# Adding the epsilon of two layer norms on GpSimd instead of VectorE in a graph-attention stage

## What was changed

VectorE no longer adds epsilon. The moments (mean and variance) of both norms lie in one buffer per slot, VectorE signals once when both are done, and GpSimd adds epsilon to both variances in one operation of 128x8 elements, waits for that, and takes the power as before. The wait of VectorE between the moments and the epsilon operation goes too.

```diff
+def layernorm_moments(dve, S, stats_done, g, rows, ln):
+    for j in range(TILES):
+        last = dve.bn_stats(ln.stats[:, j, :], rows[:, j * D:(j + 1) * D])
+    last.then_inc(stats_done, 1)
+    wait_alone(dve, S["passed"], stats_done, g + 1)
+    for j in range(TILES):
+        last = dve.bn_aggr(ln.moments[:, j, :], ln.stats[:, j, :])
+    return last
...
+        eps_tile = ctx.enter_context(nc.sbuf_tensor("att_eps", [P, 2, TILES], F32))
...
+        moments = sb("moments", [P, 2, TILES, 2])
+        for s in range(2):
+            ln1[s].moments, ln2[s].moments = moments[s][:, 0, :, :], moments[s][:, 1, :, :]
...
                 def step(i, u8):
                     u = u8 % 4
                     if not isinstance(i, int) or i >= 3:
+                        wait_alone(pool, S["passed"], S["moments"], i - 2)
+                        pool.tensor_tensor(spread[(u - 3) % 2][:, :, :], moments[(u - 3) % 2][:, :, :, 1], eps_tile[:, :, :], ALU.add)\
+                            .then_inc(S["spread"], 1)
                         wait_alone(pool, S["passed"], S["spread"], i - 2)
                         pool.tensor_tensor(root[(u - 3) % 2][:, :, :], spread[(u - 3) % 2][:, :, :], power[:, :, :], ALU.pow)\
                             .then_inc(S["root"], 1)
...
-                        last = layernorm_stats(dve, S, S["stats2"], S["moments2"], g, res[s], ln2[s], here[:, 1, :])
+                        last = layernorm_moments(dve, S, S["stats2"], g, res[s], ln2[s])
...
-                        last = layernorm_stats(dve, S, S["stats1"], S["moments1"], g, mixed[s], ln1[s], here[:, 0, :])
+                        last = layernorm_moments(dve, S, S["stats1"], g, mixed[s], ln1[s])
                     if last is None:
-                        last = dve.memset(here[:, 0, :], 1.0)
-                    last.then_inc(S["spread"], 1)
+                        last = dve.memset(moments[u % 2][:, 0, :, :], 1.0)
+                    last.then_inc(S["moments"], 1)
```

More of the change, by code:

```diff
@@ L1885, in attention_pass @@
                              "heads num_turned share skip_product skipT skipped own_back rden part logit z tanh gate keep rest gated "
-                             "mixed own_copied stats1 moments1 scale1 shift1 normed scaled_gamma affine negative plus residual "
-                             "stats2 moments2 scale2 shift2 x2_rows x2s_rows spread root filled",
+                             "mixed own_copied stats1 scale1 shift1 normed scaled_gamma affine negative plus residual "
+                             "stats2 scale2 shift2 x2_rows x2s_rows moments spread root filled",
                              "stored scaled_out", "gathered own_in mask_in cut_in")
@@ L1946, in _ @@
                 pool.memset(power[:, :, :], -0.5)
+                pool.memset(eps_tile[:, :, :], EPS)
                 for s in range(2):
-                    pool.memset(spread[s][:, :, :], 1.0)
+                    pool.memset(moments[s][:, :, :, :], 1.0)
                 pool.memset(highest[0][:, GROUP:GROUP + 1], FAR).then_inc(S["filled"], 1)
@@ L2148, in step @@
                 def step(i, u):
-                    here = spread[u % 2]
                     last = None
```

## The program it belongs to

```python
def _L1_gnn_ref(feat, src, dst, ...):
    q, k, v = ...                       # feat @ W + b, 4 heads of 32
    a = jnp.einsum('ehd,ehd->eh', q[src], k[dst]) / jnp.sqrt(jnp.float32(D))
    ...                                 # softmax over the edges of a node
    agg = jax.ops.segment_sum(sa[:, :, None] * v[src], dst, num_segments=n)
    g = jax.nn.sigmoid(jnp.concatenate([skip, rst, skip - rst], axis=-1) @ Wgate + bgate)
    rst = g * skip + (1.0 - g) * rst
    mu = jnp.mean(rst, axis=-1, keepdims=True)
    var = jnp.mean(jnp.square(rst - mu), axis=-1, keepdims=True)
    rst = (rst - mu) * jax.lax.rsqrt(var + LN_EPS) * gamma + beta
    return jnp.where(rst > 0, rst, prelu_a * rst)
...
x = _layernorm(x + _L1_gnn_ref(x, src, dst, ...), axis=-1)
```

## The kernel as it stood

| | before |
|---|---|
| time, median of 3 runs | 8519.11 us (8513.0 to 8523.49) |
| profiled execution: time, span | 8525.28 us, 8523.5 us |
| VectorE (DVE) busy, whole span | 6210.7 us, 73% |
| GpSimd (POOL) busy, whole span | 5715.5 us, 67% |
| attention stage, from its first memset to its last power | 3783.1 to 5434.4 us of the span |
| 4250 to 4650 us: PE, DVE, ACT, POOL busy | 284.43, 377.31, 246.91, 241.24 of 400 us |
| 4250 to 4650 us: granted TensorE clock | 0.79 |

### Its profile

The page is one execution under the profiler, slowest core; times in us unless marked ns, Lnnn a source line. Parts: engine busy times, 40 slices in busy tenths (PEclk is TensorE's granted clock), DMA queues, the critical chain, the costliest instruction groups (busy, mean ns, idle before and its releaser), DMA issues. The chain is left out here.

```text
span 8523.5 us, 139619 instructions
## 1 busy us (share of the span) xinstructions
PE 6946.4 (81%) x24163; PEld 3511.3 (41%) x24163; DVE 6210.7 (73%) x18847; ACT 4352.6 (51%) x9218; POOL 5715.5 (67%) x6316
## 2 busy tenths in 40 slices
PE   4899999899997999977776777699877789955554
PEld 1355554444443454435444444344322245522222
DVE  7444444477675888869999999788788878855555
ACT  0366665466665777765666666555433355510000
POOL 0677775877774777756666666687665566667777
PEclk8899999999998999987777777799855589965555
DMA  1587887455554555542222222487677678843332
GB/s 28 158 255 250 251 250 230 137 165 163 166 165 129 164 170 171 172 118 72 79 79 78 79 80 80 125 232 228 199 188 185 183 237 271 271 134 104 105 103 84
DMA packets 1346919, 1349.57 MB, mean 158 GB/s; under 512 B 310215, under 2 KB 958020, under 8 KB 1346764
## 3 DMA queue, kind: packets, MB, share of 16 engines
q1 hardware_dynamic: 1203420, 1110.74, 42.2%
q0 software_dynamic: 137984, 235.27, 11.7%
q10 hardware_dynamic: 5360, 1.99, 0.1%
HBM read 828.51 MB, written 528.35 MB: 159 GB/s over the span
## 5 line engine op out<-in xcount | busy, mean ns | idle before, releaser
L992 POOL DMA_INDIRECT conv_src_rows<-t_h,conv_at_src x784 | 822.7, 1049 | 260.3 <-issue 192.0
L1747 ACT ACTIVATE gcn_y<-bank 64x512 f32<-64x512 f32 (+1 forms) x392 | 232.8, 594 | 1367.4 <-PE bank L1684 1367.4
L1230 ACT ACTIVATE conv_phi<-bank,phi_b 128x512 f32<-128x512 f32 x588 | 402.6, 686 | 526.3 <-PE bank L1109 525.7
L1669 PE MATMUL bank<-ident,gcn_summed 128*128 128x128 f32 (+1 forms) x1568 | 336.2, 355 | 358.2 <-DVE gcn_summed L1789 351.4
L1108 PE MATMUL bank<-conv_srcT,w_src 128*128 128x512 f32 x1176 | 608.1, 599 | 5.2 <-ACT conv_srcT L1198 3.9
L1109 PE MATMUL bank<-conv_ownT,w_own 128*128 128x512 f32 x1176 | 604.7, 596 | 0.0
L1684 PE MATMUL bank<-gcn_degree,l_row 1*64 1x512 f32 (+1 forms) x784 | 589.4, 840 | 0.0
L1683 PE MATMUL bank<-gcn_agg,gcn_w 128*128 128x512 f32 (+2 forms) x784 | 581.1, 833 | 0.0
L1093 PE MATMUL bank<-conv_mean,psi_w 128*128 128x512 f32 x1176 | 555.3, 595 | 2.6 <-ACT conv_convT L1276 2.6
L1147 PE MATMUL bank<-conv_psi,psi_w 128*128 128x512 f32 x1176 | 553.5, 593 | 0.3 <-ACT conv_psi L1208 0.3
L1158 PE MATMUL bank<-conv_phi,phi_w 128*128 128x512 f32 x1176 | 553.7, 593 | 0.0
(11 more groups left out here) (350 smaller groups left out, 19488.0 us busy)
## 6 DMA issues: line engine op xcount, KB each, us to landing
conv_inv<-inv_count SPq DMA_DIRECT2D x294, 256.0 KB
t_h<-conv_rows SPq DMA_DIRECT2D x196, 256.0 KB, 4.6
t_h<-conv_n_h SPq DMA_DIRECT2D x196, 256.0 KB, 3.5
gcn_mask<-same_next SPq DMA_DIRECT2D x392, 128.0 KB
gcn_res_rows<-t_x SPq DMA_DIRECT2D x196, 256.0 KB, 2.9
conv_mask<-same_prev SPq DMA_DIRECT2D x196, 128.0 KB
conv_n_columns<-x_columns SPq DMA_DIRECT2D x98, 256.0 KB, 5.8
conv_n_rows<-x SPq DMA_DIRECT2D x98, 256.0 KB
```

What stands on the lines that cost most here:

```text
L992: pool.indirect_dma_start(rows_[:, j * D:(j + 1) * D], None, table[:, :], bass.IndirectOffsetOnAxis(ap=index[:, j:j + 1], axis=0))\
L1230: act.activation(phi[s][h][:, :], b_phi[h][:, :], ACT.Relu, bias=c.phi_b1[:, l, h:h + 1]).then_inc(S["phi_act"], 1)
```

## Forecast, written ahead of the run

The prediction took the step as a loop over ScalarE's and VectorE's work through TensorE's transposes, with VectorE late in one step of four: 98 / 4 x 0.40 = 9.8 us, so 8519 - 10 = 8509 us, range 8492 to 8526.

## Timing with the edit

Change in run time: -0.14%.

The changed kernel takes 8506.26 us (median of 20 runs, 8502.25 to 8514.9), the kernel before 8518.72 us (20 runs). The ratio is 0.9986, with a 95% interval of 0.9979 to 0.9992: a small gain, 12.5 us by the medians. The forecast was 8509 us.

A forecast was written before the change was run, and what follows sets the result against it.

The forecast's parts named there:

- VectorE was busy but not alone in limiting: Attention stage, 16.4 us step: VectorE's scan into att_ownT and ScalarE's copy into att_srcT both wait for TensorE's transposes.
- the gain lies in the one step in four where VectorE came late: Attention stage: scan starts 0.40 us after ScalarE's copy in one step of four; 98 / 4 x 0.40 = 9.8 us gained.
- VectorE would come about 1 us early: Ahead of the scan: without epsilon operations of 0.87 and 0.17 us, VectorE arrives about 1 us early, then waits for transposes.
- the wait in the long one might move to the addition that forms att_mixed: VectorE, ahead of the scan: the 0.87 us epsilon operation's wait during GpSimd's arithmetic may pass to the following addition.
- the idle time of GpSimd ahead of its power pays for the addition: GpSimd, ahead of the power: its 0.69 us wait for VectorE's epsilon operation should pay for the added addition.
- The way to a slower time: Behind the scan: att_gate waits for GpSimd's later power, some 0.3 us per step, about 8540 us; slower by over 0.2%: 0.11.

## Review

### Why the prediction was right, and where a step was off

**The main cause.** Moving the epsilon operations off VectorE freed about 1.6 us of it per step, and nearly all of that turned into a wait: ahead of its scan into att_ownT VectorE now stands idle for 1.3 to 1.7 us, until TensorE's transposes are done. Those wait for ScalarE, which goes through the application of both norms and a scaling before the copy that releases them, and the change does not touch that. With ScalarE's application and scaling for the second norm moved ahead of the first norm's, one step later, the same change was worth 153 us (8519.91 against 8366.66 us); with ScalarE as it is, 12.5 us.

**That VectorE was busy but not alone in limiting: right.** Before, the scan and ScalarE's copy into att_srcT, which wait for the same transposes, started within 0.01 us of each other in three steps of four, and VectorE's waits for the transposes ahead of the scan added up to 0.9 us from 3850 to 5400 us. Two paths of nearly the same length ended there, and a cut in one of them hardly shows. Each path was seen alone: VectorE's own work took 16.32 us per step where ScalarE's second norm was out of the way, and the path over ScalarE took 16.39 us where VectorE was relieved. Four statistics operations on VectorE of 0.86 us together, added to the changed kernel ahead of the scan, left its plain step at 16.39 us and shortened the wait to 0.87 us; behind the scan they lengthened the plain step to 17.2 us.

**That the gain lies in the one step in four where VectorE came late: right, but the sum came out partly by luck.** The forecast was 0.40 us in each of 98 / 4 = 24.5 passes of four steps, 9.8 us in all. VectorE's loop has 21 passes, with 20 turns between them; the steps ahead of it and behind it are written out. The late step is the one behind a turn, where VectorE stood idle for 0.47 us ahead of the first operation of the body, 9.7 us in the stage. Its scan came 0.38 to 0.49 us after ScalarE's copy and now comes 0.08 to 0.09 us after it. That the turn makes the step late is read from its place and size; where the turn grew to some 6 us, with the four statistics operations in the body, the scan of this step alone came 5.4 to 6.6 us late. A pass gained 0.48 us, spread over the late step and the one behind it, 9.2 us in the 19 passes measured. The stage as a whole is 12.0 us shorter; 2.7 us of that lie in its first 16 steps, which the forecast did not have and no run explains. Too many passes and too small a gain per pass nearly made up for each other.

**That VectorE would come about 1 us early: too small, with no effect on the time.** It was taken from the two operations alone, 0.87 and 0.17 us, with the guess that the wait in the long one might move to the addition that forms att_mixed. It did not move: that addition fell from 1.15 to 0.72 us as well. Before, it started 0.66 us into GpSimd's addition into att_aff, and GpSimd's next one, into att_plus, started inside it:

```profile
4503.14 1.26 POOL L1986 TENSOR_TENSOR att_aff<-att_gam,beta_row 128x512 f32<-128x512 f32 x1
...
4503.80 1.15 DVE L2272 TENSOR_TENSOR att_mixed<-att_rest,att_gated 128x512 f32<-128x512 f32 x1
...
4504.48 1.60 POOL L1991 TENSOR_TENSOR att_plus<-att_aff,att_x_rows 128x512 f32<-128x512 f32 x1
```

Now it starts 0.32 us ahead of the addition into att_aff, which grew from 1.26 to 1.51 us, and the one into att_plus fell from 1.60 to 1.28 us. So VectorE came 1.6 us early, and these two operations of GpSimd together are no longer than before (2.79 against 2.86 us). The Trainium skill, page "SBUF — State Buffer", section "Who interferes with whom", states that a VectorE instruction with two inputs in SBUF contends with a GpSimd instruction that reads SBUF, and that the order of issue decides which of them is blocked. The trace agrees in kind: of the two that overlap, the one that starts later is the long one, 1.15 us on VectorE and 1.60 us on GpSimd before, 1.51 us on GpSimd after.

**That the idle time of GpSimd ahead of its power pays for the addition: right.** The addition costs 0.21 us and 0.18 us of its own wait; the 0.69 us of waiting for VectorE is gone, and in a plain step the power ends 0.85 us after the scan's start, where it ended 1.11 us after it.

**The way to a slower time, that VectorE's att_gate operation would wait for GpSimd's power, did not come about.** Behind the scan att_gate takes 0.17 us and starts 0.35 us after the power's end. In both kernels it starts 0.08 to 0.09 us before the recorded end of the scan, so it follows the scan; before, the power happened to end at nearly the same time.

### What to carry to other kernels

A busy engine is worth relieving only up to the point where another path reaches the same wait. Look for operations on two engines that start at the same moment because both need the same third engine, with next to no idle time of the busy engine ahead of its own (before, 0.9 us in 1550 us). The same start alone does not tell, as scan and copy start together in the changed kernel too, with 1.65 us of idle time ahead of the scan. Where both hold, two paths are of nearly equal length, and a shorter chain on the other engine has to come with the change. Here an order of ScalarE's operations that does nothing by itself (ratio 0.9998) and a change on VectorE that brings 0.14% by itself brought 1.8% together.

### What the runs showed of the hardware that was not expected

Sixteen more instructions in VectorE's loop body, four statistics operations in each of its four steps, cost 5.8 us at each turn of the loop. The body before has 42 VectorE operations in a step as the timeline counts them, 168 in its four steps, and the changed one 160; they turn with a wait of 0.47 and 0.35 us. With 176 operations the first operation of the body waited 5.9 to 7.2 us at 20 turns, and the instruction queue moved 218 packets in place of 117, 1.79 MB in place of 0.96. That these extra packets are VectorE's body was read from their number and the place of the wait; no run took it apart further. The Trainium skill, page "Runtime: NRT & Kernel Launch", section "Instruction fetch mechanics", states that a taken branch to a target outside the window held in instruction memory forces a fetch before execution goes on. The extra packets and the wait agree with that. At the entry into the loop, which takes no branch back, the same operation waited 0.34 us. An experiment that adds instructions to a loop should be read by its plain steps, or built from fewer and wider instructions, which no run here tried.
